# Graph attention stage: message scaling split around the run scan, exponentials ahead of the row copy, one mask turn ahead of the run turn

## The chip, the cores and the metric

The kernel runs on one core of a Trainium2 chip. The metric is device microseconds of one execution, and lower is better. Five engines take part: TensorE (PE, its weight loads are listed as PEld), VectorE (DVE), ScalarE (ACT), GpSimd (POOL) and SyncE (SP, here only issuing transfers). Each runs its own list of instructions in the order written; semaphores tie the lists together. An instruction whose wait is not met holds back everything behind it on its engine.

## The reference, cut to what matters

The program is two layers of a graph network over 6250 nodes with 256 features and 100000 edges sorted by destination. Each layer adds a graph aggregation, a mixing branch and a feed-forward block to the node features. The change lies in the last stage, which does the second layer's graph attention, its mixing branch's end and its mixture of experts. The part of the reference that the change touches is the softmax over the edges of each destination node:

```python
alpha = leaky_relu(a_src[src] + a_dst[dst], negative_slope=0.2)
amax  = segment_max(alpha, dst)
ex    = exp(alpha - amax[dst])
denom = segment_sum(ex, dst)
msg   = xp[src] * (ex / denom[dst])[..., None]
out   = elu(segment_sum(msg, dst) + bias)
```

After it, per node: `x = x + out + mix`, then a layer norm, then a shared MLP plus the two best of four experts, added to x.

## The kernel before, in words

**Tiling.** Nodes are cut into 49 tiles of 128. The edges that end in a tile are held as 18 steps of 128 edges. For each tile the last stage (function `layer1_outputs`) gathers 18 x 128 message rows (256 features and 12 scores) from a table in HBM with 18 indirect transfers on the POOL queue (L1819), builds a mask of edges against nodes (`spread_h`, bf16, DVE L1979), finds the largest score of each node, scales the messages by the exponentials, and sums them with 18 matrix products of the mask with the messages (PE L2221).

**Turns.** The stage is a software pipeline. In one turn every engine goes once through a fixed list of parts; a name with `@1` works on the tile of one turn before, `@3` on that of three turns before. The lists are the strings `DVE_ORDER`, `ACT_ORDER` and `PE_ORDER`, and the loop `turns` calls the parts by them. Nothing else sets the order on these engines. POOL has its own loop: 5 gathers, then `roots` (a power and three small products for four different tiles, L1828 to L1834), then 13 gathers.

**Around the change, the parts in a turn are:**

- `build` (DVE L1979 to L1982) makes the mask and copies the gathered scores out.
- `exponents@1` (DVE to L2039) makes the arguments `z` of the exponentials of the tile before; `exps@1` (ACT L1871) takes the exponentials into `ex`.
- `finish@2` (DVE to L2064) ends the aggregation of two tiles before.
- `rows` (ACT L1853) copies the turned scores from PSUM; `scan` (DVE L1987) makes a running maximum along each run of equal destinations; `turn_run` (PE L2198) turns the result back; `last_of_run` (DVE L1991 to L1672) splits it into three bf16 parts; `pick` (PE L2204) picks the value of each node.
- `norm@3` (DVE L2090) writes `xf`, the normalised input of the expert block. It waits for `roots` on POOL. `turned@3` (PE L2257) turns it, `xf_turned` (ACT L1925) copies it, `layer_1@3` (PE L2265, L2270, L2273) multiplies it with the gate's and the experts' first weights, `layer_2@3` (PE L2279, L2281) with the second ones.
- `scale@1` (DVE L2047, L2048, twice, one for each half of 9 steps) multiplies the messages by `ex`. `sums@1` (PE L2221) waits for each half.
- `gates@3` (ACT L1937) takes the exponentials of the gate; `gate_2@3` (DVE from L2116) goes on from them.
- `weigh@3` (DVE L2142) waits for `layer_2`; `attend@0` and `outputs@3` follow and end the turn.
- `st0`, `st1`, `st2` (PE L2192) turn the mask in three pieces of six steps; ACT L1858 copies each out.

Of the kernel before, what the change touches and what calls it, by code (L numbers as in the profile page):

```python
# [53 lines left out]
ATANH_MAX = math.atanh(MAXNORM)  # L54
NODES_OF_EDGES_PAD = 1 << 20
EARLY = 5
DVE_ORDER = ("build@0 exponents@1 finish@2 scan@0 norm@3 tangent@1 scale@1 last_of_run@0 gate_1@3 sum_up@2 gate_2@3 "
             "node_max@0 gate_3@3 weigh@3 attend@0 outputs@3")
ACT_ORDER = ("expand@1 rows@0 exps@1 st0@0 elu@2 xf_turned@3 st1@0 scale@0 square4@1 tanh@2 layer_1@3 st2@0 gates@3 picks@0 relu@-1 "
             "ratios@3 layer_2@3 fetches@0 weights@3 hx_turned@3 square3@0 copies0@-1 mixed_turned@0 copies1@-1 square2@-1")  # L60
PE_ORDER = ("scores@0 residual@1 turn_run@0 st0@0 turned@3 st1@0 layer_1@3 st2@0 pick@0 sums@1 layer_2@3 "
            "lift0@-1 fetch@0 turn_weighed@3 outputs@3 turn_mixed@0 lift1@-1")


# [1610 lines left out]
def layer1_outputs(nc, g):  # L1675


    with ExitStack() as ctx:
# [10 lines left out]
        rows_t, run = sb("e_rowst", [S4, 2 * P]), sb("e_run", [S4, P])  # L1689
# [48 lines left out]
        s = {n: sem("e_" + n) for n in names}  # L1738
# [12 lines left out]
        def turns(parts, order):  # L1751

            steps = [item.split("@") for item in order.split()]
            for turn in range(-1, T + 4):
                for name, late in steps:
                    t = turn - int(late)
                    if 0 <= t < T:
                        parts[name](t)
# [86 lines left out]
        def _(act):  # L1845
# [105 lines left out]
            def hx_turned(t):  # L1951
# [7 lines left out]
                   "square4": square4, "tanh": tanh, "xf_turned": xf_turned, "layer_1": layer_1, "gates": gates, "ratios": ratios,  # L1959
                   "layer_2": layer_2, "weights": weights, "hx_turned": hx_turned}, ACT_ORDER)  # L1960

        @block.vector
        def _(dve):
# [74 lines left out]

                dve.tensor_scalar(z[:, 0:S4], mine.rearrange("p j h -> p (j h)"), 0.0, None, ALU.min).then_inc(s["z_ready"], 1)  # L2039

            def scale(t):
                dve.wait_ge(s["ex_ready"], t + 1)
                for half in range(2):
                    part = slice(half * HALF, half * HALF + HALF)
                    e = ex[:, t % 2, half * HALF * 4:(half + 1) * HALF * 4]
                    features = messages[:, t % 3, part, 0:D].rearrange("p j (h n) -> p j h n", h=4)
                    dve.tensor_tensor(features, features, e.rearrange("p (j h) -> p j h", h=4).unsqueeze(3).broadcast_to([P, HALF, 4, 64]), ALU.mult)  # L2047
                    dve.tensor_copy(messages[:, t % 3, part, D:D + 4], e.rearrange("p (j h) -> p j h", h=4)).then_inc(s["scaled"], 1)  # L2048

            def finish(t):  # L2050
                mine = own[:, t % 4, :]
                own_ex = ex[:, t % 2, S4:S4 + 4]
                dve.tensor_tensor(heads(mine[:, 0:D]), heads(mine[:, 0:D]), wide(own_ex, 64), ALU.mult)
                dve.tensor_tensor(own_den[:, :], mine[:, D + 8:D + 12], own_ex, ALU.mult)
                dve.drain()
                dve.wait_ge(s["agg_done"], t + 1)
                dve.tensor_tensor(den[:, :], agg_ps[:, D:D + 4], own_den[:, :], ALU.add)
                dve.drain()
                dve.reciprocal(den[:, :], den[:, :])
                dve.tensor_tensor(agg[:, :], agg_ps[:, 0:D], mine[:, 0:D], ALU.add)  # L2060
                dve.drain()
                dve.tensor_tensor(heads(agg[:, :]), heads(agg[:, :]), wide(den[:, :], 64), ALU.mult)
                dve.drain()
                dve.tensor_tensor(agg[:, :], agg[:, :], b_gat[:, :], ALU.add).then_inc(s["agg_ready"], 1)  # L2064
# [81 lines left out]
            def outputs(t):  # L2146
                dve.wait_ge(s["expert_done"], t + 1)
                if t >= 2:
# [23 lines left out]
            dve.tensor_tensor(bn_b[:, :], beta[:, :], bn_t[:, :], ALU.subtract)  # L2172
            dve.drain()
            dve.sem_inc(s["bn_ready"], 1)
            turns({"build": build, "scan": scan, "last_of_run": last_of_run, "node_max": node_max, "exponents": exponents, "scale": scale, "finish": finish,
                   "tangent": tangent, "sum_up": sum_up, "norm": norm, "attend": attend, "gate_1": gate_1, "gate_2": gate_2, "gate_3": gate_3,
                   "weigh": weigh, "outputs": outputs}, DVE_ORDER)

        @block.tensor
        def _(pe):  # L2180
# [43 lines left out]
            def lift(r):  # L2224
                def part(t):
                    pe.wait_ge(s["h_in"], t + 1)
                    pe.wait_ge(s["m_copied"], t * 2 + r)
                    for c in range(3):
                        pe.transpose(m_ps[0][:, c * P:(c + 1) * P], conv_in[:, t % 2, r * 3 + c, :], g.ident[:, :])
                    for c in range(3):  # L2230
                        last = pe.matmul(m_ps[1][:, c * P:(c + 1) * P], conv_in[:, t % 2, r * 3 + c, :], w_pw[:, r * 3 + c, :], start=True, stop=True)  # L2231
                    last.then_inc(s["m_done"], 1)
                return part
# [59 lines left out]
            def outputs(t):  # L2293
# [4 lines left out]
                for c in range(2):  # L2298
# [4 lines left out]
                   "sums": sums, "lift0": lift(0), "lift1": lift(1), "turn_mixed": turn_mixed, "residual": residual, "turned": turned, "layer_1": layer_1, "layer_2": layer_2,  # L2303
                   "turn_weighed": turn_weighed, "outputs": outputs}, PE_ORDER)

# [101 lines left out]
```

## Time and profile before

| What | Value |
|---|---|
| median of 3 runs | 4195.46 us (4192.41 to 4197.46) |
| the profiled execution, its own time | 4195.51 us |
| span of the profiled execution | 4193.8 us |
| last stage within the span, from its first mask at 2393.07 us | 1800.7 us, 49 tiles |
| busy over the whole span | PE 3220.7, PEld 2774.6, DVE 2568.7, ACT 1727.7, POOL 2238.8 us |
| mean granted TensorE clock | 0.866 of full speed |

The profile comes from one execution. Busy time is time in which an engine worked; the shares over the whole program mix stages with different limits, so the last stage has to be read from its own stretch. A row of the timeline has the start in us, the duration in us, the engine, the line, the operation, the tile written and the tile read, and in brackets how long the engine stood idle before it and what ended that. Where several instructions of a line follow each other they are one row with their count. The mark "POOLq" or "DVEq" stands for that engine's own instruction queue, here the step that raises the semaphore.

### The profile page before, as it was taken

How to read it: one execution, taken by the hardware profiler on the slowest of the kernel's cores; microseconds unless marked ns; L12 is line 12 of the kernel's file. 1: busy time of each engine (PE TensorE's matmuls, PEld its weight loads, DVE VectorE, ACT ScalarE, POOL GpSimd, SP SyncE). 2: the span in 40 equal slices, each digit the busy share in tenths (PEclk: the TensorE clock that was granted, in tenths of full speed). 3: DMA queues.
4: the chain of work that ended last, by engine and by line, in shares of the span. 5: the costliest groups of instructions: out<-in, count | busy, mean ns of one | idle time of the engine just before them, and what ended most of it. 6: DMA issues, size and time to landing. Idle time of an engine off the chain costs nothing. (4 is left out here: it accounts for less than half of the span.)

```text
span 4193.8 us, 60524 instructions
## 1 busy us (share of the span) xinstructions
PE 3220.7 (77%) x18623; PEld 2774.6 (66%) x18623; DVE 2568.7 (61%) x7144; ACT 1727.7 (41%) x4514; POOL 2238.8 (53%) x2269
## 2 busy tenths in 40 slices
PE   0269979889888778999468457777778877778877
PEld 0147668778777667888457446666666666666665
DVE  6445455656666561000576468877878888778775
ACT  0035534444444232333123245555555555555553
POOL 2167777777777402222440276666666666666660
PEclk9989989999999869999789768888887888888777
DMA  4153344444444316777344533333333333333330
GB/s 137 46 185 100 109 120 129 126 130 124 126 128 134 84 52 210 232 234 229 108 142 131 145 96 92 93 94 94 93 94 94 93 91 94 94 91 93 92 88 13
DMA packets 320777, 488.39 MB, mean 116 GB/s; under 512 B 55600, under 2 KB 242187, under 8 KB 320459
## 3 DMA queue, kind: packets, MB, share of 16 engines
q0 software_dynamic: 94752, 264.28, 22.7%
q1 hardware_dynamic: 225707, 220.27, 16.5%
q8 instruction: 151, 2.47, 0.3%
q14 instruction: 167, 1.37, 0.1%
HBM read 398.73 MB, written 85.63 MB: 115 GB/s over the span
## 5 line engine op out<-in xcount | busy, mean ns | idle before, releaser
L1819 POOL DMA_INDIRECT e_messages<-att_table,e_src x882 | 986.9, 1119 | 293.0 <-issue 293.0
L761 POOL DMA_INDIRECT b_messages<-sup_table,e_src x882 | 891.2, 1010 | 275.0 <-issue 267.7
L962 PE MATMUL b_agg<-b_messages,b_spread 128*128 128x256 f32 x1764 | 433.1, 396 | 84.0 <-DMA b_messages<-sup_table,e_src 84.0
L962 PEld LDWEIGHTS b_agg<-b_messages,b_spread 128*128 128x128 f32 x1764 | 336.3, 198 | 136.0 <-issue 90.2
L2221 PE MATMUL e_aggps<-e_messages,e_spread 128*128 128x260 f32 x1764 | 402.7, 387 | 0.0
L2221 PEld LDWEIGHTS e_aggps<-e_messages,e_spread 128*128 128x128 f32 x1764 | 334.1, 192 | 49.8
L1330 POOL DMA_INDIRECT d_rows<-xe_table,slot_token x112 | 105.8, 945 | 410.3 <-PE d_turn L1370 260.4
L772 ACT ACTIVATE b_spread<-b_mask,e_weight 128x128 f32<-128x128 bf16 x882 | 267.4, 391 | 126.2 <-PE b_agg L962 124.4
L1359 DVE TENSOR_TENSOR d_y<-d_down,d_w 128x512 f32<-128x512 f32 x56 | 38.8, 692 | 388.1 <-PE d_down L1391 388.1
L2047 DVE TENSOR_TENSOR e_messages<-e_messages,e_ex 128x2304 f32<-128x2304 f32 x98 | 251.5, 2566 | 0.0
L1391 PE MATMUL d_down<-d_w,d_hidden 128*128 128x256 f32 x896 | 202.5, 379 | 0.0
L1041 PEld LDWEIGHTS b_q<-b_h1t,b_w 128*128 128x128 f32 x1568 | 195.8, 203 | 3.9
L806 ACT ACTIVATE b_hidden<-b_q,b_b 128x128 f32<-128x128 f32 x392 | 112.1, 368 | 206.4 <-PE b_q L1041 206.4
L1041 PE MATMUL b_q<-b_h1t,b_w 128*128 128x128 f32 x1568 | 194.4, 285 | 0.0
L1828 POOL TENSOR_SCALAR e_bounded<-e_rootin 128x4 f32<-128x4 f32 x52 | 13.8, 264 | 330.4 <-ACT e_squares L1897 278.4
L1023 PE MATMUL b_down<-b_w,b_hidden 128*128 128x256 f32 x784 | 182.3, 386 | 1.6 <-ACT b_hidden L806 1.6
L1391 PEld LDWEIGHTS d_down<-d_w,d_hidden 128*128 128x128 f32 x896 | 166.0, 190 | 20.3
L2242 PE MATMUL e_f<-ident,e_mixed 128*128 128x128 f32 x196 | 50.0, 404 | 156.6 <-DVE e_mixed L2104 156.6
L2095 DVE RECIPROCAL e_divisor<-e_divisor 128x512 f32<-128x512 f32 x49 | 164.0, 3347 | 0.4
L1023 PEld LDWEIGHTS b_down<-b_w,b_hidden 128*128 128x128 f32 x784 | 144.9, 190 | 25.3 <-ACT b_hidden L806 2.2
L2273 PE MATMUL e_f<-e_xft,e_xw 128*128 128x128 f32 x784 | 156.9, 385 | 0.0
L2273 PEld LDWEIGHTS e_f<-e_xft,e_xw 128*128 128x128 f32 x784 | 155.7, 303 | 0.0
(442 smaller groups left out, 7499.0 us busy)
## 6 DMA issues: line engine op xcount, KB each, us to landing
d_w<-L_ffn_down SPq DMA_DIRECT2D x56, 640.0 KB, 5.3
d_w<-L_ffn_up SPq DMA_DIRECT2D x56, 514.0 KB, 4.2
conv<-c_conv SPq DMA_DIRECT2D x49, 384.0 KB, 2.8
e_conv<-conv SPq DMA_DIRECT2D x49, 384.0 KB, 3.6
y_table<-d_y SPq DMA_DIRECT2D x56, 256.0 KB, 2.2
b_messages<-sup_table,e_src POOLq DMA_INDIRECT x882, 2.8
e_messages<-att_table,e_src POOLq DMA_INDIRECT x882
att_table<-c_table SPq DMA_DIRECT2D x49, 134.0 KB, 2.0
```

Of the source, the lines that this page charges most:

```text
L761: pool.indirect_dma_start(messages[:, q % MSG, j, :], None, g.sup_table[:, :], bass.IndirectOffsetOnAxis(ap=g.e_src[:, e:e + 1], axis=0)). ...
L772: last = act.activation(spread[:, q % SPR, j, :], mask[:, q % MSK, j, :], ACT.Copy, scale=g.e_weight[:, e:e + 1])
L806: last = act.activation(hidden[:, o, :], up_ps[u][:, c * P:(c + 1) * P], ACT.Relu, bias=b_1[:, o:o + 1])
L962: last = pe.matmul(agg_ps[t % 2][:, 0:D], spread[:, q % SPR, c % HALF, :], messages[:, q % MSG, c % HALF, :], start=j == 0, stop=j == STEP ...
L1023: pe.matmul(down_ps[:, 0:D], hidden[:, o, :], w_2[:, o, :], start=o == 0, stop=False)
L1041: last = pe.matmul(up_ps[u][:, (o % 4) * P:(o % 4 + 1) * P], w_1[:, c, o * P:(o + 1) * P], h1_t[:, c, :], start=c == 0, stop=c == 1)
L1391: last = pe.matmul(down_ps[i % 2][:, r * D:(r + 1) * D], hidden[:, i % 2, c, r * P:(r + 1) * P], w_2[:, i % WB, c * D:(c + 1) * D], start= ...
L1819: pool.indirect_dma_start(messages[:, t % 3, j, :], None, g.att_table[:, :], bass.IndirectOffsetOnAxis(ap=g.e_src[:, t * STEPS + j:t * STE ...
L2047: dve.tensor_tensor(features, features, e.rearrange("p (j h) -> p j h", h=4).unsqueeze(3).broadcast_to([P, HALF, 4, 64]), ALU.mult)
L2095: dve.reciprocal(divisor[:, :, :], divisor[:, :, :])
L2221: last = pe.matmul(agg_ps[:, 0:D + 4], spread[:, j, :], messages[:, t % 3, j, 0:D + 4], start=j == 0, stop=j == STEPS - 1)
L2273: last = pe.matmul(f_ps[0][:, e * P:(e + 1) * P], x_w1[:, e, c, :], xf_t[:, c, :], start=c == 0, stop=c == 1)
```

## The change

Three strings that set the order of a turn are edited, and the DVE's `scale` is cut into two parts so that one half can stand ahead of the scan. No arithmetic changes.

```diff
-DVE_ORDER = ("build@0 exponents@1 finish@2 scan@0 norm@3 tangent@1 scale@1 last_of_run@0 gate_1@3 ...
+DVE_ORDER = ("build@0 exponents@1 finish@2 scale0@1 scan@0 norm@3 tangent@1 scale1@1 last_of_run@0 gate_1@3 ...
-ACT_ORDER = ("expand@1 rows@0 exps@1 st0@0 elu@2 xf_turned@3 st1@0 scale@0 ...
+ACT_ORDER = ("expand@1 exps@1 rows@0 st0@0 elu@2 xf_turned@3 st1@0 scale@0 ...
-PE_ORDER = ("scores@0 residual@1 turn_run@0 st0@0 turned@3 st1@0 layer_1@3 ...
+PE_ORDER = ("scores@0 residual@1 st0@0 turn_run@0 turned@3 st1@0 layer_1@3 ...
...
-            def scale(t):
-                dve.wait_ge(s["ex_ready"], t + 1)
-                for half in range(2):
+            def scale(half):
+                def run(t):
+                    dve.wait_ge(s["ex_ready"], t + 1)
                     part = slice(half * HALF, half * HALF + HALF)
                     e = ex[:, t % 2, half * HALF * 4:(half + 1) * HALF * 4]
                     features = messages[:, t % 3, part, 0:D].rearrange("p j (h n) -> p j h n", h=4)
                     dve.tensor_tensor(features, features, e.rearrange(...), ALU.mult)
                     dve.tensor_copy(messages[:, t % 3, part, D:D + 4], ...).then_inc(s["scaled"], 1)
+                return run
```

On DVE, in a turn in the middle of the last stage, this stood from the end of `finish` to the beginning of `last_of_run`. L2064 ends `finish`, L1987 is the scan, L2090 writes xf, L2069 is `tangent`, L2047 with L2048 is one half of the scaling.

```order
L2064 TENSOR_TENSOR e_agg<-e_agg,e_bgat 128x256
L1987 SCALAR_TENSOR_TENSOR e_run<-e_rowst 72x128
L2090 TENSOR_SCALAR e_xf<-e_xrows,e_mv,e_root 128x256
L2069 SCALAR_TENSOR_TENSOR e_ft<-e_f,e_cut,e_bres 128x256
L2047 TENSOR_TENSOR e_messages<-e_messages,e_ex 128x9x256
L2048 COPY e_messages<-e_ex 128x9x4
L2047 TENSOR_TENSOR e_messages<-e_messages,e_ex 128x9x256
L2048 COPY e_messages<-e_ex 128x9x4
L1991 CAST e_runh<-e_last 128x18
```

The same place on DVE in the changed kernel, where lines behind the split have moved by one (L2064 is now L2065, L2090 is L2091, L2069 is L2070):

```order
L2065 TENSOR_TENSOR e_agg<-e_agg,e_bgat 128x256
L2047 TENSOR_TENSOR e_messages<-e_messages,e_ex 128x9x256
L2048 COPY e_messages<-e_ex 128x9x4
L1987 SCALAR_TENSOR_TENSOR e_run<-e_rowst 72x128
L2091 TENSOR_SCALAR e_xf<-e_xrows,e_mv,e_root 128x256
L2070 SCALAR_TENSOR_TENSOR e_ft<-e_f,e_cut,e_bres 128x256
L2047 TENSOR_TENSOR e_messages<-e_messages,e_ex 128x9x256
L2048 COPY e_messages<-e_ex 128x9x4
L1991 CAST e_runh<-e_last 128x18
```

One half of the scaling, two instructions, now stands ahead of the scan, the writing of xf and `tangent`; the other half stays where both were.

On PE, from the turn of the scores to the first product of `layer_1`, before (L2250 is `residual`, L2198 the run turn, L2192 a piece of the mask, L2257 the turn of xf, L2265 the gate product):

```order
L2185 MATMUL e_rowps<-ident,e_first 72x128
L2250 MATMUL e_f<-e_wres,e_mixedt 128x256 x4
L2198 MATMUL e_rowps<-ident,e_run 128x72
L2192 MATMUL e_st<-e_identh,e_spreadh 128x128 x6
L2257 MATMUL e_f<-ident,e_xf 128x128 x2
L2192 MATMUL e_st<-e_identh,e_spreadh 128x128 x6
L2265 MATMUL e_fetchps<-e_gw,e_xft 128x4 x2
```

The same place on PE in the changed kernel (all these lines are one higher):

```order
L2186 MATMUL e_rowps<-ident,e_first 72x128
L2251 MATMUL e_f<-e_wres,e_mixedt 128x256 x4
L2193 MATMUL e_st<-e_identh,e_spreadh 128x128 x6
L2199 MATMUL e_rowps<-ident,e_run 128x72
L2258 MATMUL e_f<-ident,e_xf 128x128 x2
L2193 MATMUL e_st<-e_identh,e_spreadh 128x128 x6
L2266 MATMUL e_fetchps<-e_gw,e_xft 128x4 x2
```

The first piece of the mask, which waits for nothing of this part of DVE's turn, stands ahead of the run turn instead of behind it. On ACT the two instructions L1853 (row copy) and L1871 (exponentials), which follow L1849 (the mask's copy to f32), change places.

## Rows read from the trace of the kernel before

**Rows 1.** Window of 44 turns: length, busy PE, PEld, DVE, ACT, POOL, PEclk, DMA, GB/s.
```profile
2531.76:4095.25 1563.49, 1236.33 (x7745) 1058.39 (x7745) 1254.15 (x3346) 829.07 (x1937) 955.03 (x963) 0.81 0.34 92
```

**Rows 2.** Waits in that stretch: us in total, times, longest us.
```profile
DVE e_run L1987 <- ACT e_rowst L1853: 72.9, 44, 2.0
...
DVE e_xf L2090 <- POOLq L1834: 46.6, 44, 1.3
...
DVE e_hidx L2142 <- PE e_f L2281: 22.0, 38, 1.2
...
PE e_rowps L2204 <- DVEq L1996: 11.7, 26, 0.9
```

**Rows 3.** Timeline of DVE in one turn, 3241.87 to 3277.23.
```profile
3241.87 2.55 DVE L1979 TENSOR_TENSOR e_spreadh<-node,e_dst 128x2304 bf16<-128x2304 f32 x1
...
3250.34 0.42 DVE L1987 TENSOR_TENSOR_SCAN e_run<-e_rowst 72x128 f32<-72x128 f32 x1 [1.70 <-ACT e_rowst L1853]
3251.79 0.41 DVE L2090 TENSOR_SCALAR e_xf<-e_xrows,e_mv,e_root 128x256 f32<-128x256 f32 x1 [1.03 <-POOLq L1834]
...
3252.51 2.59 DVE L2047 TENSOR_TENSOR e_messages<-e_messages,e_ex 128x2304 f32<-128x2304 f32 x1
...
3255.13 2.54 DVE L2047 TENSOR_TENSOR e_messages<-e_messages,e_ex 128x2304 f32<-128x2304 f32 x1
...
3262.96 0.15 DVE L2116 RECIPROCAL e_gates<-e_gates 128x1 f32<-128x1 f32 x1
...
3269.87 0.42 DVE L2142 TENSOR_TENSOR e_hidx<-e_f,e_xb 128x256 f32<-128x256 f32 x1 [0.53 <-PE e_f L2281]
...
3277.23 2.55 DVE L1979 TENSOR_TENSOR e_spreadh<-node,e_dst 128x2304 bf16<-128x2304 f32 x1
```

**Rows 4.** Timeline of ACT in the same turn.
```profile
3249.95 0.36 ACT L1853 COPY e_rowst<-e_rowps 72x256 f32<-72x256 f32 x1
3250.21 0.27 ACT L1871 ACTIVATE e_ex<-e_z 128x76 f32<-128x76 f32 x1
...
3261.71 0.24 ACT L1937 ACTIVATION_READ_ACCUMULATOR e_gatee<-e_gate,e_gatem 128x1 f32 x1
```

**Rows 5.** Timeline of PE in the same turn.
```profile
3250.82 0.28 PE L2198 MATMUL e_rowps<-ident,e_run 72*128 72x72 f32 x1 [1.92 <-DVE e_run L1987]
...
3252.26 0.69 PE L2257 MATMUL e_f<-ident,e_xf 128*128 128x128 f32 x2 [0.83 <-DVE e_xf L2090]
...
3253.41 1.02 PE L2265 MATMUL e_fetchps<-e_gw,e_xft 128*128 128x4 f32 x4
...
3259.96 0.60 PE L2204 MATMUL e_rowps<-e_runh,e_spreadh 128*128 128x13 bf16 x18 [0.35 <-DVEq L1996]
...
3268.83 1.00 PE L2281 MATMUL e_f<-e_xw,e_hidx 128*128 128x64 f32 x8
```

**Rows 6.** PE, a turn with the quickest and one with a slow way to the pick.
```profile
2932.52 0.69 PE L2257 MATMUL e_f<-ident,e_xf 128*128 128x128 f32 x2 [0.43 <-DVE e_xf L2090]
...
2940.22 0.60 PE L2204 MATMUL e_rowps<-e_runh,e_spreadh 128*128 128x13 bf16 x18 [0.68 <-DVEq L1996]
...
3216.40 0.69 PE L2257 MATMUL e_f<-ident,e_xf 128*128 128x128 f32 x2 [0.42 <-DVE e_xf L2090]
...
3224.61 0.60 PE L2204 MATMUL e_rowps<-e_runh,e_spreadh 128*128 128x13 bf16 x18
```

**Rows 7.** Timeline of POOL in the turn of Rows 3 to 5.
```profile
3250.01 1.05 POOL L1830 TENSOR_TENSOR e_root<-e_bounded,e_exponent 128x4 f32<-128x4 f32 x1 [1.63 <-issue]
...
3251.52 0.19 POOL L1833 TENSOR_TENSOR e_length<-e_bounded,e_root 128x1 f32<-128x1 f32 x1
...
3253.92 2.01 POOL L1819 DMA_INDIRECT e_messages<-att_table,e_src  x1 [0.30 <-issue]
...
3260.05 0.95 POOL L1819 DMA_INDIRECT e_messages<-att_table,e_src  x1 [0.30 <-issue]
```

**Rows 8.** Window of the same turn, columns as in Rows 1.
```profile
3254.00:3258.00 4.00, 4.00 (x20) 4.00 (x20) 3.99 (x6) 3.30 (x7) 3.69 (x2) 0.50 0.27 69
```

More of the change, by code:

```diff
@@ L56 @@
 EARLY = 5
-DVE_ORDER = ("build@0 exponents@1 finish@2 scan@0 norm@3 tangent@1 scale@1 last_of_run@0 gate_1@3 sum_up@2 gate_2@3 "
+DVE_ORDER = ("build@0 exponents@1 finish@2 scale0@1 scan@0 norm@3 tangent@1 scale1@1 last_of_run@0 gate_1@3 sum_up@2 gate_2@3 "
              "node_max@0 gate_3@3 weigh@3 attend@0 outputs@3")
-ACT_ORDER = ("expand@1 rows@0 exps@1 st0@0 elu@2 xf_turned@3 st1@0 scale@0 square4@1 tanh@2 layer_1@3 st2@0 gates@3 picks@0 relu@-1 "
+ACT_ORDER = ("expand@1 exps@1 rows@0 st0@0 elu@2 xf_turned@3 st1@0 scale@0 square4@1 tanh@2 layer_1@3 st2@0 gates@3 picks@0 relu@-1 "
              "ratios@3 layer_2@3 fetches@0 weights@3 hx_turned@3 square3@0 copies0@-1 mixed_turned@0 copies1@-1 square2@-1")
-PE_ORDER = ("scores@0 residual@1 turn_run@0 st0@0 turned@3 st1@0 layer_1@3 st2@0 pick@0 sums@1 layer_2@3 "
+PE_ORDER = ("scores@0 residual@1 st0@0 turn_run@0 turned@3 st1@0 layer_1@3 st2@0 pick@0 sums@1 layer_2@3 "
             "lift0@-1 fetch@0 turn_weighed@3 outputs@3 turn_mixed@0 lift1@-1")
@@ L2174, in _ @@
             dve.sem_inc(s["bn_ready"], 1)
-            turns({"build": build, "scan": scan, "last_of_run": last_of_run, "node_max": node_max, "exponents": exponents, "scale": scale, "finish": finish,
+            turns({"build": build, "scan": scan, "last_of_run": last_of_run, "node_max": node_max, "exponents": exponents, "scale0": scale(0), "scale1": scale(1), "finish": finish,
                    "tangent": tangent, "sum_up": sum_up, "norm": norm, "attend": attend, "gate_1": gate_1, "gate_2": gate_2, "gate_3": gate_3,
```

## The prediction

> **What bounds the kernel now.** I read the waits first, then one turn of the timeline on each engine, since a turn repeats. From 2531.76 to 4095.25 us there are 44 turns in 1563.49 us, 35.53 us each [rows 1]. DVE is busy for 1254.15 us of it, 28.5 us a turn; no engine is full by a simple sum. DVE stands idle at three places: 72.9 us for ACT's row copy ahead of the scan, 46.6 us for POOL's roots ahead of the writing of xf, 22.0 us for the second expert layer on PE [rows 2]. That is 1.66, 1.06 and 0.50 us a turn. The last one is the one to look at: in 38 of 44 turns DVE reaches L2142 and has to wait for PE, so in these turns the time is set by PE's chain and not by DVE's own work.
>
> The chain of one turn, counted from the start of the mask build at 3241.87 [rows 3, 5]: xf is begun at 9.92 and its turn on PE at 10.39; from there to the pick (L2204) 7.70, of which 0.35 is a wait for DVE's split of the runs; from the pick to the end of L2281 9.87 (3259.96 to 3269.83); 0.04 to DVE's L2142; 7.36 from there to the next build at 3277.23. 10.39 + 7.70 + 9.87 + 0.04 + 7.36 = 35.36, the turn's whole length. The reader is to see that everything after the writing of xf hangs on PE, and that DVE's work between xf and L2142 lies beside it. What comes before xf on DVE is on the path; what comes after it is not, but for the 0.5 us by which DVE waits.
>
> **The half scaling ahead of the scan.** Its start needs the exponentials. ACT begins the row copy at 3249.95, which is 8.08 in the turn; the exponentials take that place and need 0.27 us [rows 4], so the first half starts at about 8.38 (0.03 for the semaphore, as between L1853's end at 3250.31 and the scan). The idle time ahead of the scan thus stays, now ahead of the scaling, at about 1.6 us. From one half to the next on DVE 2.62 us pass (3252.51 to 3255.13) [rows 3]. So the scan starts at 11.00 instead of 8.47, and with 0.35 us from the start of the scan to the next instruction (its 0.42 less what overlaps) xf is begun at 11.35 instead of 9.92. The 1.03 us wait for the roots [rows 3] is gone, since they are there at 9.92. Cost at the head of PE's chain: 11.35 - 9.92 = +1.43 us. What DVE gets back is the wait of 1.03 and a little of the one before it, so it comes to the split of the runs and to the gate about 1.1 us earlier; this gain lies beside PE's chain.
>
> **What absorbs some of the 1.43.** At the pick PE now waits for DVE's split, 11.7 us in 44 turns, 0.27 a turn [rows 2]. DVE's split comes earlier and PE later, so this wait vanishes: -0.27.
>
> **Exponentials ahead of the row copy.** This costs the row copy 0.27 us, which is hidden: the scan cannot start before 11.00 and the copy now ends at about 8.08 + 0.27 + 0.36 = 8.7. Nothing, unless the scaling in front of it went away.
>
> **Mask turn ahead of the run turn.** PE stood idle for 1.92 us ahead of the run turn [rows 5], and the piece now runs in that gap, so ACT has copied it and done the elu before xf comes. Between the xf turn and the gate product lie 1.15 us in the turn of rows 5, and ACT's copy of xf in it can no longer be late. Bounds: nothing, or 0.4 us, an estimate (a third of the 1.19 us between the two ways to the pick in rows 6). I take -0.10 a turn. The piece gives nothing else, for run turn and xf turn both wait for DVE at 11.4 and 11.8.
>
> **POOL beside the moved half.** In the turn of rows 7 POOL's power runs from 8.14 to 9.19 and its last product starts at 9.65, while DVE before was idle or in the 0.42 us scan. Now the moved half covers 8.38 to 10.92. Beside the same instruction a gather took 2.01 us (3253.92 to 3255.93) instead of 0.95 [rows 7], and it ended 0.83 us after the first half's end at 3255.10 [rows 3]: POOL was held until the scaling was done. If the short instructions behind the power are held in the same way, they end only after 10.92: the cut at about 11.1, the last product between 11.3 and 11.55, since the scan stands in front of it. So xf starts between 11.4 and 11.65 instead of 11.35. Bounds: 0 and +0.30; I take +0.15, the middle, because DVE itself arrives only at 11.35. The Trainium skill, SBUF — State Buffer, section "Who interferes with whom", says that a DVE instruction with two SBUF inputs contends with a GpSimd instruction that reads SBUF and that the one that starts first keeps the shared pair for its whole length. By that rule the trace agrees for the gather (2.01 against 0.95 us), and the rule would hold the small products fully, the +0.30 end.
>
> **Sum.** +1.43 - 0.27 - 0.10 + 0.15 = +1.21 us a turn, so 36.7 us instead of 35.5. It counts for the 44 steady turns and one more at the start, where the experts' chain already runs; the first three turns and the drain at the end are taken as unchanged. 45 x 1.21 = +54 us. The profiled execution took 4195.51 us for a span of 4193.8, the median of the runs is 4195.46, so the same addition holds for it: 4250 us. The change makes the kernel slower by 1.3%.
>
> **The size of PE's part.** From the xf turn to the pick, less the wait, PE needed 7.02 us in a quick turn (2932.52 to 2940.22 less 0.68) and 8.21 in a slow one [rows 6]. In that stretch the granted clock is 0.50, that is 1.2 GHz, after idle gaps such as the 1.92 us one [rows 5, 8]. The gap ahead of the run turn grows: about 4 us, from 7.5 to 11.4. So I see no reason for a faster way, and none for a much slower one, since nearly all of it is at the lower level already. With 7.02 in all turns (mean now: 35.53 - 10.39 - 9.87 - 0.04 - 7.36 - 0.27 = 7.60) the turn would lose only 0.6, with 8.2 it would lose 1.8: +27 and +81 us.
>
> **The rivals.**
> *A, faster.* The clock on PE stays at its upper level through the expert products, because the mask piece now stands in the gap. Then the stretch from gate product to pick, 6.2 us [rows 5], could fall towards half. The point from which it decides: xf turn at 11.97, and L2281 must end by 27.96 as now, so the way to the pick must be under 27.96 - 9.87 - 11.97 = 6.12 us. Below that DVE's gain counts, up to 1.1 us; half of it is 0.5 x 45, 4173 us. Against it: the quickest way is 7.02, and PE's clock fell after a gap of less than 2 us.
> *B, no change.* The slack at the pick and ACT's lateness are larger than my means, and the quick way to the pick rules. It needs the 1.43 to be absorbed down to 0.15, so a way of 7.60 - 1.06 = 6.5 us in the mean. 4195 to 4204.
> *C, the power is held too.* The power starts at 8.14, the moved half at 8.38. If POOL fetches its operands late, it ends at 10.92 + 0.9 = 11.8, and with the 0.73 us from the power's end to xf now (9.19 to 9.92) xf starts at 12.55, 1.2 later than without: 45 x 1.05 more than forecast, 4297 us. For it: the gather of rows 7. Against it: the power starts first, and a few operands are read at once.
> *D, the split gives nothing.* If the exponentials were late, the moved half would only wait longer. They are ahead of the row copy on which the scan waits now, so this adds nothing.
>
> **How the numbers follow.** What can be told from no change is 0.2%, 8.4 us. Forecast (4212 to 4280) 0.77; C and whatever is dearer (above 4280) 0.10; A 0.05; B 0.06; a small loss of 4204 to 4212 0.02. The forecast's own range is 4212 to 4280, from 0.37 to 1.9 us a turn. The range for 8 times in 10 takes in a good part of C: 4212 to 4298. Faster 0.05, same 0.06, slower 0.89.
>
> **What would show it.** The turn is 36.7 us long. DVE waits about 1.6 us for the exponentials at the first L2047, hardly for the rows at L1987 and less than 0.3 us at L2091 for the roots. DVE's gain must turn up as new waits: ACT's gate exponentials end at 3261.95, 20.1 in the turn, and DVE takes them at 3262.96, 21.1 [rows 3, 4]. These exponentials follow layer_1 on PE, so they move to about 21.4 to 22 while DVE arrives at 20.1: a new wait of 1 to 2 us at L2117, with L2143 still waiting for L2282 for some tenths. PE's wait ahead of the run turn grows from 2 to about 4 us and the wait at the pick vanishes. POOL's small products L1832 and L1833 last over 1 us together, if they are held. The forecast is wrong if PE reaches the pick less than 7 us after the xf turn, or if the xf turn starts much off 11.8 to 12.1.

## The result and the profile after

The changed kernel takes 4237.15 us in the median (4235.39 to 4240.16, 4 runs), the kernel before on the same chips 4193.93 us (4192.1 to 4197.46, 4 runs). The ratio is 1.0104, 95% interval 1.0088 to 1.0119: slower by 1.0%, 43 us, where 54 us were forecast. The profiled execution has a span of 4235.4 us, 41.6 us more than the 4193.8 us of before.

Three windows of the changed kernel's trace: the 44 steady turns, the start of the last stage, and its drain (columns as in rows 1).

```profile
2525.96:4133.23 1607.27, 1242.91 (x7745) 1076.55 (x7745) 1254.46 (x3345) 828.85 (x1937) 954.26 (x963) 0.80 0.33 90
2388.67:2525.96 137.29, 80.54 (x507) 67.09 (x508) 86.88 (x206) 65.27 (x132) 95.40 (x92) 0.69 0.35 95
4133.23:4235.40 102.17, 75.21 (x374) 60.49 (x373) 55.08 (x176) 32.49 (x90) 8.75 (x16) 0.75 0.03 10
```

Against [rows 1] the 44 turns take 1607.27 instead of 1563.49 us, 43.8 us more; a turn is 36.53 us instead of 35.53. DVE has the same 1254 us of work, so the time is waiting. The stage's start is 1.4 us shorter than before, its drain 3.6 us longer, and the stage begins 4.4 us earlier, in code that the change doesn't touch: 43.8 - 1.4 + 3.6 - 4.4 = 41.6 us.

The waits of the changed kernel in the 44 turns (us in total, times, longest):

```profile
PE e_rowps L2199 <- DVE e_run L1987: 192.9, 44, 5.6
...
DVE e_messages L2047 <- ACT e_ex L1871: 68.8, 44, 1.9
DVE e_gates L2117 <- ACT e_gatee L1937: 66.5, 44, 2.0
...
DVE e_hidx L2143 <- PE e_f L2282: 45.4, 44, 1.4
...
DVE e_xf L2091 <- POOLq L1834: 1.2, 1, 1.2
```

Beside [rows 2]: DVE's wait for the row copy (72.9) is now one for the exponentials (68.8); the wait for the roots (46.6) is gone but for a single turn; in their place DVE waits 66.5 us for the gate's exponentials, where it did not wait before, and 45.4 instead of 22.0 for the second expert layer. PE's wait at the pick (11.7) is gone.

One turn of the changed kernel on DVE, the counterpart of [rows 3]; its start is 3256.50.

```profile
3256.50 2.55 DVE L1979 TENSOR_TENSOR e_spreadh<-node,e_dst 128x2304 bf16<-128x2304 f32 x1
...
3264.86 2.56 DVE L2047 TENSOR_TENSOR e_messages<-e_messages,e_ex 128x2304 f32<-128x2304 f32 x1 [1.59 <-ACT e_ex L1871]
...
3267.43 0.41 DVE L1987 TENSOR_TENSOR_SCAN e_run<-e_rowst 72x128 f32<-72x128 f32 x1
3267.91 0.41 DVE L2091 TENSOR_SCALAR e_xf<-e_xrows,e_mv,e_root 128x256 f32<-128x256 f32 x1
...
3278.58 0.16 DVE L2117 RECIPROCAL e_gates<-e_gates 128x1 f32<-128x1 f32 x1 [1.98 <-ACT e_gatee L1937]
...
3286.19 0.42 DVE L2143 TENSOR_TENSOR e_hidx<-e_f,e_xb 128x256 f32<-128x256 f32 x1 [1.32 <-PE e_f L2282]
```

The moved half starts at 8.36 in the turn, the scan at 10.93, and xf is written from 11.41 on, where it was 9.92. The same turn on PE, the counterpart of [rows 5]:

```profile
3263.13 0.50 PE L2193 MATMUL e_st<-e_identh,e_spreadh 128*128 128x128 bf16 x6
3267.90 0.38 PE L2199 MATMUL e_rowps<-ident,e_run 72*128 72x72 f32 x1 [4.27 <-DVE e_run L1987]
3268.38 0.69 PE L2258 MATMUL e_f<-ident,e_xf 128*128 128x128 f32 x2
...
3269.53 1.02 PE L2266 MATMUL e_fetchps<-e_gw,e_xft 128*128 128x4 f32 x4
...
3276.27 0.60 PE L2205 MATMUL e_rowps<-e_runh,e_spreadh 128*128 128x13 bf16 x18
...
3285.14 1.00 PE L2282 MATMUL e_f<-e_xw,e_hidx 128*128 128x64 f32 x8
```

The xf turn is at 11.88 (10.39 before), the gate product 1.15 us behind it, the pick follows without a wait, and L2282 ends at 29.64 (27.96 before). DVE goes on at 29.69. And POOL in the same turn, the counterpart of [rows 7]:

```profile
3264.62 1.04 POOL L1830 TENSOR_TENSOR e_root<-e_bounded,e_exponent 128x4 f32<-128x4 f32 x1 [1.63 <-issue]
3265.83 1.68 POOL L1832 TENSOR_SCALAR e_cut<-e_root 128x2 f32<-128x2 f32 x1 [0.16 <-issue]
3267.57 0.25 POOL L1833 TENSOR_TENSOR e_length<-e_bounded,e_root 128x1 f32<-128x1 f32 x1
```

The small product L1832, 128 x 2 numbers, takes 1.68 us. It starts at 3265.83 and ends at 3267.51, 0.09 us after the scaling beside it (3264.86 + 2.56 = 3267.42).

The last product, L1833, ends at 3267.82 and xf is begun 0.09 us later. In all 44 turns this distance is 0.07 to 0.09 us, the same as in the turns in which the trace names POOL as the releaser of xf. And xf is begun 0.48 us after the scan, while an instruction behind a scan that had nothing to wait for started 0.33 to 0.39 us after it, here in the first turn of the stage:

```profile
2400.77 0.42 DVE L1987 TENSOR_TENSOR_SCAN e_run<-e_rowst 72x128 f32<-72x128 f32 x1 [9.33 <-ACT e_rowst L1853]
2401.11 0.17 DVE L1991 CAST e_runh<-e_last 128x18 bf16<-128x18 f32 x1
```

So by these distances POOL's roots still come last at xf in the changed kernel, about 0.13 us after DVE would be ready. DVE's idle time in front of xf is only 0.07 us (the scan ends at 3267.84), and the table of waits lists it in one turn alone.

### The profile page after: what moved, and what is told of

The parts are those of the page before. It is cut to its first block and busy times, and to the rows that moved or that the text cites. A ratio compares the mean times of both kernels' runs of the same rounds, so it can differ in the third digit from the quotient of the medians.

```text
span 4235.4 us, 60524 instructions
## 1 busy us (share of the span) xinstructions
PE 3230.3 (76%) x18623; PEld 2795.0 (66%) x18623; DVE 2567.8 (61%) x7144; ACT 1726.4 (41%) x4514; POOL 2235.6 (53%) x2269
## 5 line engine op out<-in xcount | busy, mean ns | idle before, releaser
L1819 POOL DMA_INDIRECT e_messages<-att_table,e_src x882 | 915.0, 1037 | 293.0 <-issue 293.0
L2047 DVE TENSOR_TENSOR e_messages<-e_messages,e_ex 128x2304 f32<-128x2304 f32 x98 | 252.3, 2574 | 70.6 <-ACT e_ex L1871 70.6
L2199 PE MATMUL e_rowps<-ident,e_run 72*128 72x72 f32 x49 | 17.2, 351 | 204.8 <-DVE e_run L1987 204.8
L2274 PE MATMUL e_f<-e_xft,e_xw 128*128 128x128 f32 x784 | 155.6, 382 | 0.0
```

What stands on the lines that cost most here:

```text
L1819: pool.indirect_dma_start(messages[:, t % 3, j, :], None, g.att_table[:, :], bass.IndirectOffsetOnAxis(ap=g.e_src[:, t * STEPS + j:t * STE ...
L2274: last = pe.matmul(f_ps[0][:, e * P:(e + 1) * P], x_w1[:, e, c, :], xf_t[:, c, :], start=c == 0, stop=c == 1)
```

## The experiments

Theory 1: PE's chain from xf to the second expert layer sets the turn, and the half scaling in front of xf puts it off by 1.5 us. Theory 2: POOL's small operations are held while a scaling runs, and this can set when xf is written. The rivals are that the new ACT and PE orders cost the time, or the split as such.

### The split alone

```diff
-ACT_ORDER = ("expand@1 exps@1 rows@0 st0@0 ...
+ACT_ORDER = ("expand@1 rows@0 exps@1 st0@0 ...
-PE_ORDER = ("scores@0 residual@1 st0@0 turn_run@0 turned@3 ...
+PE_ORDER = ("scores@0 residual@1 turn_run@0 st0@0 turned@3 ...
```

> The message scaling is split around the scan as in the changed kernel; the orders of ACT and PE are those of before. Theory 1 (the half scaling puts off xf, and PE's chain from xf sets the turn): xf is written at about 11.4 in the turn, and since the first mask piece now stands behind the late run turn, the xf turn comes another 0.4 to 0.6 us later and ACT's copy of xf too; the turn is 0.5 us longer than in the changed kernel, 37.0 us, 4255 to 4265 us. Rival (the new PE and ACT orders cost the time): close to before, 4194 us.

Measured: 4285.81 us (4283.52 to 4286.7, 4 runs), ratio 1.0228 (1.0211 to 1.0245); a steady turn is 37.57 us. The direction is theory 1's, but the time is 21 us above the range I gave. PE and ACT of this kernel in one turn:

```profile
2762.18 0.38 PE L2199 MATMUL e_rowps<-ident,e_run 72*128 72x72 f32 x1 [5.21 <-DVE e_run L1987]
2762.35 0.85 PE L2193 MATMUL e_st<-e_identh,e_spreadh 128*128 128x128 bf16 x6
2762.99 0.64 PE L2258 MATMUL e_f<-ident,e_xf 128*128 128x128 f32 x2
...
2765.14 1.02 PE L2266 MATMUL e_fetchps<-e_gw,e_xft 128*128 128x4 f32 x4 [0.17 <-ACT e_xft L1925]
```

```profile
2763.23 0.80 ACT L1858 COPY e_spreadt<-e_st 128x768 bf16<-128x768 bf16 x1 [4.13 <-PE e_st L2193]
...
2764.74 0.35 ACT L1925 COPY e_xft<-e_f 128x256 f32<-128x256 f32 x1
```

In the mean the xf turn is 0.6 us later than in the changed kernel, as expected, though not only by the late mask piece: the exponentials, behind the row copy again, let the half scaling start at 8.64 in the turn instead of 8.37, and xf is written at 11.69 instead of 11.45. And the gate product follows the xf turn after 2.15 us instead of 1.15. ACT copies the late mask piece only from 2763.23 on, does the two steps of the elu, and gets to xf at 2764.74. So the new orders don't cost; once the half scaling stands there they save 1.0 us a turn, 49 us. That I had not seen: I had counted the mask piece on PE and not ACT's list behind it.

### The ACT and PE orders alone

The kernel before with the two strings of the changed kernel; DVE as before.

> Only the orders of ACT and PE are changed, the scaling is whole and behind the scan as before. Theory 1: xf is still written at 9.92 in the turn, since the roots decide it; the xf turn to gate product gap shrinks from 1.27 to 1.15 us; nothing or a gain of up to 0.15 us a turn, 4186 to 4194 us. Rival (the new orders cost the time): 4237 us.

Measured: 4185.66 us (4180.15 to 4188.28, 10 runs), ratio 0.9987 (0.9977 to 0.9997). A turn is 35.43 us; from the xf turn to the gate product 1.04 us pass in the mean. The gain is about 5 us, as theory 1 said. So the two new orders alone cost nothing, and the loss comes in with the half scaling in front of the scan.

### Three steps instead of nine ahead of the scan

```diff
+                    lo, hi = ((0, 3), (3, STEPS))[half]
-                    part = slice(half * HALF, half * HALF + HALF)
+                    part = slice(lo, hi)
...
-                    for j in range(half * HALF, half * HALF + HALF):
+                    for j in range(*((0, 3), (3, STEPS))[half]):
```

> The changed kernel with the split at 3 and 15 steps instead of 9 and 9, on DVE and in PE's sums. Theory 1: the first part needs about 0.95 us instead of 2.6, the scan starts at 9.4 and xf at 9.9, where the roots are there; the whole loss of 1.5 us at xf goes while DVE still gains its idle time ahead of the scan, so it is at or below before: 4165 to 4190 us. Rival (the split by itself, with its wait for the exponentials, or the new orders cost the time): 4225 us or more.

Measured: 4164.17 us (4161.74 to 4170.44, 4 runs), ratio 0.994 (0.9923 to 0.9956), a turn of 34.91 us. With the same split, the same new wait and the same orders, only six steps fewer ahead of xf, the kernel is 73 us faster than the changed one and 27 us faster than before. The first part fits in DVE's idle time: the scan starts at 9.32 in the turn and xf is begun at 10.1, after a wait of 0.39 us for the roots. So it is the length of what stands ahead of xf that costs, not the split.

### xf ahead of the scan

```diff
-DVE_ORDER = ("... finish@2 scale0@1 scan@0 norm@3 tangent@1 scale1@1 ...
+DVE_ORDER = ("... finish@2 scale0@1 norm@3 tangent@1 scan@0 scale1@1 ...
-PE_ORDER = ("scores@0 residual@1 st0@0 turn_run@0 turned@3 ...
+PE_ORDER = ("scores@0 residual@1 st0@0 turned@3 turn_run@0 ...
```

> The changed kernel with the writing of xf and tangent ahead of the scan on DVE, and the xf turn ahead of the run turn on PE. DVE is ready for xf at 11.0 in the turn instead of 11.4. Theory 2 (POOL's small products are held until the moved half ends, and are there at 11.35 only): xf starts at 11.35, a new wait of 0.3 to 0.4 us on DVE for the roots, at most 0.1 us a turn is won, 4232 to 4237 us. Rival (POOL is not on the path, DVE's order alone sets xf): xf at 11.0, 0.45 us a turn less, 4217 us.

Measured: 4265.32 us (4262.88 to 4268.74, 4 runs), ratio 1.0181 (1.0164 to 1.0198), a turn of 37.05 us. Neither theory gave that time. On DVE, theory 2 is seen; one turn from 2747.49 on:

```profile
2758.84 0.41 DVE L2091 TENSOR_SCALAR e_xf<-e_xrows,e_mv,e_root 128x256 f32<-128x256 f32 x1 [0.33 <-POOLq L1834]
2759.57 0.45 DVE L1987 TENSOR_TENSOR_SCAN e_run<-e_rowst 72x128 f32<-72x128 f32 x1
```

DVE was ready at 11.02 in the turn and waited 0.33 us for the roots, until 11.35. In the mean xf is begun at 11.38 instead of 11.45: with DVE ready that much earlier only 0.07 us are won, which agrees with roots that hold xf at this place in both kernels. The loss comes on PE:

```profile
2759.31 0.69 PE L2258 MATMUL e_f<-ident,e_xf 128*128 128x128 f32 x2 [5.20 <-DVE e_xf L2091]
2760.08 0.38 PE L2199 MATMUL e_rowps<-ident,e_run 72*128 72x72 f32 x1
2760.26 0.84 PE L2193 MATMUL e_st<-e_identh,e_spreadh 128*128 128x128 bf16 x6
2760.89 0.96 PE L2266 MATMUL e_fetchps<-e_gw,e_xft 128*128 128x4 f32 x4
```

The run turn now stands behind the xf turn and waits for the later scan, and the second mask piece and the gate product are queued behind it. The gate product begins at 13.40, against 13.03 in the changed kernel, and in the mean the pick is 0.51 us later, which is the 0.52 us of the turn. The kernel put a new wait into PE's chain, so its time settles nothing; what it shows is DVE's wait of 0.33 us and when xf starts.

### The exponentials ahead of the mask's copy

```diff
-ACT_ORDER = ("expand@1 exps@1 rows@0 st0@0 ...
+ACT_ORDER = ("exps@1 expand@1 rows@0 st0@0 ...
```

> The changed kernel with ACT's exponentials also ahead of the mask's copy to f32, so that the first half of 9 steps can start as soon as DVE has ended finish, at about 6.85 in the turn, and ends at 9.4. The row copy is then at 8.7 and the scan at 9.5. Theory 2 (any POOL operation that reads while a scaling runs is held until it ends, the power too): the power starts at 8.13 in the middle of the moved half, ends at about 10.3 instead of 9.2, the roots come at 11.0 instead of 9.9 and xf with them, with a new wait of about 1 us on DVE; turn about 36.1, 4215 to 4225 us. Rival (only DVE's order counts): xf at 10.0, all of the loss gone and 2.7 us of idle time won on DVE, 4160 to 4180 us.

Measured: 4208.84 us (4203.9 to 4210.9, 5 runs), ratio 1.0036 (1.0022 to 1.005), a turn of 35.84 us. POOL and DVE of one turn, from 2849.93 on:

```profile
2858.05 2.02 POOL L1830 TENSOR_TENSOR e_root<-e_bounded,e_exponent 128x4 f32<-128x4 f32 x1 [1.63 <-issue]
2860.24 0.25 POOL L1832 TENSOR_SCALAR e_cut<-e_root 128x2 f32<-128x2 f32 x1 [0.16 <-issue]
```

```profile
2856.61 2.55 DVE L2047 TENSOR_TENSOR e_messages<-e_messages,e_ex 128x2304 f32<-128x2304 f32 x1
...
2859.18 0.41 DVE L1987 TENSOR_TENSOR_SCAN e_run<-e_rowst 72x128 f32<-72x128 f32 x1
2860.82 0.41 DVE L2091 TENSOR_SCALAR e_xf<-e_xrows,e_mv,e_root 128x256 f32<-128x256 f32 x1 [1.23 <-POOLq L1834]
```

The scaling runs from 2856.61 to 2859.16. The power starts within it, takes 2.02 us instead of 1.04 and ends 0.91 us after it. So it made almost no progress while the scaling ran. DVE could have written xf at 9.66 and waited 1.23 us, until 10.89. This is rival C's mechanism, brought about by the order: POOL alone sets xf here, 1 us a turn later than at 9.9. The power ends at 10.14, where I had expected about 10.3, and the time is 6 us below my range.

### layer_2 ahead of the sums, in the kernel before

```diff
-PE_ORDER = ("... st2@0 pick@0 sums@1 layer_2@3 ...
+PE_ORDER = ("... st2@0 pick@0 layer_2@3 sums@1 ...
```

> The kernel before with one change: PE does layer_2 ahead of the message sums instead of behind them, so DVE gets the second expert layer some 7 us earlier. Theory 1 (PE's chain from xf to layer_2 sets the turn by 0.5 us): the wait of DVE at L2142 vanishes, 35.0 us a turn, 4165 to 4175 us. Rival (DVE's wait there is only slack of another chain): within 5 us of before.

Measured: 4161.69 us (4156.66 to 4163.15, 4 runs), ratio 0.9922 (0.9905 to 0.9939), a turn of 34.85 us. DVE has no wait left at L2142. The 22.0 us of waits in [rows 2] were the end of the bounding chain: taking PE's sums out of it gives 32 us, 3 us more than the range I gave and more than the wait. In the mean the scan starts at 8.19 in the turn instead of 8.46 and xf at 9.78 instead of 9.94.

### layer_2 ahead of the sums, in the changed kernel

The same edit in the changed kernel.

> The changed kernel (halves of 9 and 9) with layer_2 ahead of the sums on PE. If only PE's way from xf through the sums to layer_2 carries the loss, then without it DVE's own gain of 1 us a turn is worth its full amount and it is faster than the kernel before with that order (4162 us). If the late xf also reaches DVE over ACT's gate exponentials, as the wait of 1.5 us at L2117 in the changed kernel says, xf at 11.4 gives gate_2 at 21.7, the end of gate_3 at 28.8 and a turn of about 36.0 us: 4200 to 4220 us, still slower than 4162.

Measured: 4179.86 us (4174.79 to 4186.12, 10 runs), ratio 0.9976 (0.9967 to 0.9986), a turn of 35.13 us. It is slower than the kernel before with the same edit (4161.69), by 18 us in the times and by 23 us if the two ratios are compared (0.9976 and 0.9922), as the two ran on different chips. Neither of my two cases came: it isn't faster than that kernel, and it is 20 us below the range that I gave for the late xf. What DVE waits for here, from 2600 to 4000 us:

```profile
DVE e_gates L2117 <- ACT e_gatee L1937: 57.3, 40, 2.3
DVE e_messages L2047 <- ACT e_ex L1871: 31.5, 40, 1.6
DVE e_xf L2091 <- POOLq L1834: 25.7, 21, 1.2
```

With the sums out of the way the late xf still reaches DVE: over layer_1 and ACT's gate exponentials (57.3 us), and in 21 turns POOL's power falls inside the moved half and DVE waits for the roots (25.7 us).

### layer_2 ahead of the sums, with three steps

> The changed kernel, split at 3 and 15 steps, with layer_2 ahead of the sums on PE. Theory 1: in the three-step kernel the turn is 34.9 us; if PE's chain still ends it there, taking it off gives 34.1 to 34.5 us, 4130 to 4150 us. Rival (the gate's exponentials on ACT or DVE's own work set the turn by now): 4160 to 4166 us, as with three steps alone.

The edits of the two kernels above together. Measured: 4142.79 us (4137.98 to 4143.85, 4 runs), ratio 0.9877 (0.9861 to 0.9894), a turn of 34.41 us, within theory 1's numbers. The roots have in part taken over: DVE's wait at the writing of xf is 50.6 us between 2600 and 4000 us, against 15.6 in the three-step kernel.

### Four steps, exponentials ahead of the mask's copy

```diff
-ACT_ORDER = ("expand@1 exps@1 rows@0 st0@0 ...
+ACT_ORDER = ("exps@1 expand@1 rows@0 st0@0 ...
...
+                    lo, hi = ((0, 4), (4, STEPS))[half]
...
-                    for j in range(half * HALF, half * HALF + HALF):
+                    for j in range(*((0, 4), (4, STEPS))[half]):
```

> The changed kernel, split at 4 and 14 steps, with ACT's exponentials ahead of the mask's copy. The first part runs from about 6.85 to 8.1 in the turn, before POOL's power starts at 8.13. Both theories: POOL is not held, the scan starts at 8.75, xf at 9.92 as before, and DVE wins 1.2 us ahead of the scan instead of 0.9; 4150 to 4165 us. If it is slower than the three-step kernel (4164 us), another wait has taken over.

Measured: 4136.7 us (4134.81 to 4138.88, 4 runs), ratio 0.9867 (0.985 to 0.9883), a turn of 34.32 us, 13 us below the range I gave. POOL's power keeps its 1.04 us, xf is written at 9.92 as in the kernel before, and DVE's wait for PE remains (waits from 2600 to 4000 us):

```profile
DVE e_xf L2092 <- POOLq L1834: 36.7, 41, 1.2
DVE e_run L1987 <- ACT e_rowst L1853: 25.1, 41, 0.9
DVE e_hidx L2144 <- PE e_f L2283: 18.9, 33, 1.5
```

Where the 1.2 us a turn that are won against before lie can be read on PE's chain. The start of xf gives nothing (9.95 in the mean against 9.94). The gate product follows the xf turn after 0.95 us instead of 1.27. From there to the pick, less the wait at it, PE needs 5.49 us in the mean instead of 6.29, and the wait itself is 0.17 instead of 0.27. In 37 of the 44 turns this way is 5.6 us or less, against 5 in the kernel before and 13 in the changed one. DVE's share is that its split of the runs is there in time: in the kernel with the ACT and PE orders alone PE waited 0.59 us a turn for it at the pick. Why PE's quick way has become the usual one, I have not tested; in the turn that begins at 2872.34 the granted clock is 0.50 from 2883.88 to 2887.00 and 0.71 in the mean from there to the pick at 2889.66.

This is the version that beats both: 57 us less than before, 100 us less than the changed kernel, with the same idea and a first part that ends before xf can be written and before POOL's power starts.

### The same with layer_2 ahead of the sums

> The four-step kernel (first part of 4 steps, exponentials ahead of the mask's copy) with layer_2 ahead of the sums on PE as well. In the four-step kernel DVE still waits 0.5 us a turn for layer_2 and 0.9 us for the roots. Theory 1: the first wait goes, 33.9 us a turn, 4115 to 4125 us, unless the late sums put off finish and the masks of the next turn. Rival (another wait takes its place, as the roots did in the three-step kernel with this order): 4130 to 4140 us.

Measured: 4135.23 us (4130.65 to 4140.91, 4 runs), ratio 0.9869 (0.9853 to 0.9886): no difference to the one above that can be told. The rival's time holds: the wait for layer_2 goes, and in the steady turns the wait for the roots grows from 0.91 to 1.21 us and one of 0.23 us for the gate's exponentials comes. PE's way from the gate product to the pick is back at 6.17 us, from 5.49.

## Why the prediction came out as it did

The sign, the mechanism and the order of the size held; the forecast was 54 us, the result 43. What it had not foreseen is a quicker way on PE. Term by term, over 44 turns:

- **The delay of xf.** Forecast +1.43 us, and +0.15 for POOL. Together +1.58; measured from 9.94 to 11.45 in the mean, +1.51. The half scaling is the cause: it alone gave the loss, and six steps less took it away. Without the roots xf would have begun at about 11.30 in the mean (the scan at 10.95 and 0.35 us), so DVE's own part is about +1.36, a little less than 1.43.
- **POOL's part** came out as forecast. The hold is real (L1832 1.68 us instead of 0.25) and ends with the half scaling, so L1833 ends at 11.32 and xf starts at 11.41, at the near end of the 11.4 to 11.65 of the forecast. The scan did not hold the last product as well: it took 0.25 us beside the scan. By the distances in the section on the result this is about 0.13 us a turn on the path, and 0.03 more from the one turn with a long wait, against the 0.15 forecast. It is read from distances; no run takes POOL's hold away and leaves the half scaling where it is.
- **The slack at the pick**, -0.27, was right: PE doesn't wait there any more. **ACT's copy** of xf: forecast -0.10, measured 1.27 to 1.15 us, -0.12.
- **The way from gate product to pick** is the step that missed: I had left it at its mean. It went from 6.29 to 6.17 us, -0.12, and one of my signs failed here. I wrote that less than 7 us from the xf turn to the pick would prove the forecast wrong. 13 of the 44 turns do it. The 7.02 us that I took for the quickest way were not even the quickest before: less the wait at the pick, the xf turns at 2577.61, 3110.25 and 3963.63 reach it in 6.88, 6.76 and 6.77 us. Two turns of the changed kernel that follow one another, the first being the one shown above:

```profile
3272.25 3.62 PE L2274 MATMUL e_f<-e_xft,e_xw 128*128 128x128 f32 x16
...
3305.50 0.69 PE L2258 MATMUL e_f<-ident,e_xf 128*128 128x128 f32 x2
...
3309.37 2.42 PE L2274 MATMUL e_f<-e_xft,e_xw 128*128 128x128 f32 x16
...
3311.96 0.60 PE L2205 MATMUL e_rowps<-e_runh,e_spreadh 128*128 128x13 bf16 x18
```

7.89 us in the one, 6.46 in the other: the same 16 records of L2274 take 3.62 us where the granted clock is 0.50 throughout, and 2.42 where it rises to its upper level in the middle (0.80 in the mean of 3309.51 to 3311.61). The quick case existed before too, but there the wait for DVE's split of the runs hid it: no turn was shorter than 7.39 us with the wait.
- **Sum of a turn:** 1.51 - 0.27 - 0.12 - 0.12 = +1.00 us, the 43.8 us of the 44 turns. Forecast +1.21.
- **The new waits** came where they were put: 1.51 us a turn at L2117, about 1.6 at the first L2047, and 1.03 at L2143, more than the "some tenths" of the prediction.

**Rival C**, the held power, is real and happened once. In the turn from 3109.28 on, POOL's power started 0.06 us after the scaling:

```profile
3117.70 3.40 POOL L1830 TENSOR_TENSOR e_root<-e_bounded,e_exponent 128x4 f32<-128x4 f32 x1 [1.93 <-issue]
```

```profile
3117.64 2.56 DVE L2047 TENSOR_TENSOR e_messages<-e_messages,e_ex 128x2304 f32<-128x2304 f32 x1 [1.59 <-ACT e_ex L1871]
...
3121.85 0.41 DVE L2091 TENSOR_SCALAR e_xf<-e_xrows,e_mv,e_root 128x256 f32<-128x256 f32 x1 [1.22 <-POOLq L1834]
```

It took 3.40 us instead of 1.04, and this turn, of 37.85 us, is the longest of the 44. In the others the power was 0.01 to 0.24 us ahead of the scaling and kept its 1.04 us. The 0.24 us between the two starts, on which the prediction set its chance for C, thus saved the kernel some 50 us, an estimate from this turn's xf, begun at 12.57 instead of 11.41, in all 44 turns.

**Rival A**, a clock that stays up, is out: in the changed kernel too the expert products begin at a granted clock of 0.50, and PE's longest wait grew to 4.4 us in the mean. **B** is out by the interval. A quicker PE is not out for other versions: the four-step kernel has most of its gain from one. Why the length of PE's way repeats in threes (37.0, 35.6 and 36.5 us a turn) I have not tested; that it goes with when the clock rises is seen, the cause of the rhythm is not.

## What to carry to other kernels

Filling an engine's idle time pays only if the filler ends before the thing that the bounding chain waits for: here 1.6 us of idle time could take three steps (a gain of 27 us), and four steps once the exponentials stood ahead of the mask's copy (57 us, most of it on PE), while nine steps, 2.6 us, pushed the chain back by 1.5 us and cost 43 us. Ask which engine's wait ends last in a turn, and follow its chain back to the instruction that starts it; that instruction's new start, less the slack on the way, gives a first price of an order change on another engine. When a part is moved later on one in-order engine, look also at what stands behind it on the engines that take its result: in the split alone, the mask piece that came late on PE, with its copy and the elu behind it on ACT, was most of another 1.0 us a turn, as much as the changed kernel's whole loss.

## What the runs showed of the hardware

A VectorE multiplication of two SBUF tensors (2.55 us) held GpSimd operations that started while it ran: a product on 128 x 2 numbers took 1.68 us instead of 0.25, the power 3.40 or 2.02 us instead of 1.04, a gather begun 1.4 us into it 2.01 instead of 0.95. A gather begun with it, within 0.01 us, was hardly held: it took 1.10 us in each of the 44 turns of the changed kernel. A power that had started 0.01 us ahead of it was not held and kept 1.04 us; nor did it hold the multiplication, which took 2.56 us beside a power begun 0.24 us earlier and 2.58 to 2.60 us in the three turns where both began within 0.02 us. The Trainium skill, SBUF — State Buffer, section "Who interferes with whom", says that the instruction that starts first keeps the shared pair for its whole length and the other one blocks. The trace agrees on the side where VectorE is first, but for the gather that began with it. Where GpSimd was first, the multiplication lost 0.05 us at most beside a power of 1.04 us, so there the measurement decides. The running scan (0.41 us), with two SBUF inputs as well, added only 0.06 us to the product L1833, which started beside it (0.25 instead of 0.19), and that product ended 0.02 us before the scan did.
